# A causal mask added by TensorE, a reordered second attention and a taller bias product in a four-layer hybrid

## The chip, the cores and the metric

The kernel runs on all 8 cores of one Trainium2 chip. Each core works on its own 2 images of a batch of 16, and the cores exchange nothing. The time is that of the slowest core, in microseconds (us) on the device. In the profile PE is TensorE, DVE is VectorE, ACT is ScalarE and POOL is GpSimd.

## The reference

Four layers follow each other on x of (16, 96, 16, 16); only the shapes of one core's two images stand here.

```python
# 1 a row recurrence (LSTM over the 16 rows of an image), then a skip
for r in range(16):
    s = conv1d(h, w_s2s) + conv(x, w_i2s * mask)[row r]
    o, f, i, g = split(sigmoid(s), 4);  c = f * c + i * g;  h = o * tanh(c)
x = x + conv1x1(h_rows, w_skip * mask) + b_skip
# 2 two 16x16 reflection chains applied to the group-normalised image
x = x + Av-and-Ah-product(group_norm(x))
t = tokens(x)                                  # 256 tokens of 96 channels per image
for layer in range(2):                         # 3, 4: attention, then experts
    n = layer_norm(t)
    q, k, v = n @ Wq, n @ Wk, n @ Wv           # 6 heads of 16
    w = softmax(where(causal, q @ k.T * scale, -inf))
    t = t + (w @ v) @ Wo + bo
    n = layer_norm(t)
    share = softmax(n @ gate_w + gate_b), the top 2 of 4 kept and normalised
    t = t + sum_e share_e * (gelu(n @ w1_e + b1_e) @ w2_e + b2_e)   # hidden 384
```

## The kernel before

The five engines have queues written out by hand; every wait is on a counting semaphore. Most products run in a two-part form: an operand is rounded (the "high" part) and the rest (the "low" part) is subtracted and multiplied separately.

**Recurrence.** Row r goes TensorE (`hidden_gates`), ScalarE (gate sigmoids, L370 to L376), VectorE (`i_kept`, L1024, a scan, L1027), ScalarE (tanh), VectorE (two writes of `hid`), and TensorE again. Beside it stand: on TensorE the input gates of the next row, skip products (`skip`), and in rows 10 to 15 `select` (three small products), `transpose_image`, `map_sums` and `mix` of the second stage; on ScalarE the rounding of the weights (`round_weights`, in the rows that ROUND_ROWS names, each waiting for its load); on VectorE `beside_gates(r)`: reflections (`reflect_dot`, `reflect_add`: the 16 reflections of the second stage, two a row in rows 2 to 9), skip additions, low parts of the weights. The loads are issued on SP in the order lstm, const, att 0, ffn 0, att 1, ffn 1.

**Attention.** The images b = 0 and 1 are worked on in turn. `project_qk` makes queries and keys of two heads at a time (j = 0, 1, 2); ScalarE and VectorE split them (`round_qk`, `split_qk`). `scores` makes plain scores with a mask, VectorE takes their block maxima (`reduce_scores`, `make_shift`), TensorE transposes the maxima (`transpose_shift`) and ScalarE copies them (`copy_shift`). `shifted_scores` makes the transposed scores, keys on the partitions, less the shift; ScalarE takes their exponential (`exp`), one head at a time, into probs_T. GpSimd then writes zeros over the masked half of the two diagonal blocks of each head (`causal`, L314 and L316), and only then may `weighted_values` (L752, three heads at a time) multiply them with the values. `copy_pv`, `transpose_pv`, `normalise_heads`, `transpose_heads`, `copy_heads` and `project_heads` follow. The plain scores' mask is a product of two constant tiles, 64 rows high (L706). GpSimd also computes the powers that the layer norms (`rstd`) and gates wait for, from the same queue.

**Experts.** Twelve steps i per image (four experts, three parts): `expert_hidden` makes three products of 256 columns, ScalarE the gelu, `expert_out` two products with four passes of 96 columns. At the first part of each expert the bias is put into the bank first, as a product of 2 rows: `ones_r` [2, 128] by `b2_split` [2, 2 x 96] (L813). The second layer's first attention steps for image 0 stand among the last steps of image 1 in the first expert layer.

`keep_warm` issues products of a zero tile, 512 columns each, whose result nobody reads (L527).

## Time and profile before

| | us |
|---|---|
| median of 3 runs | 173.05 (172.77 to 174.04) |
| the profiled execution | 174.6 |
| its span, slowest core (core 4) | 172.9 |
| its span, fastest core (core 5) | 164.7 |
| busy on core 4: TensorE, VectorE, ScalarE, GpSimd | 152.0, 93.6, 82.3, 32.4 |

The span goes from the first to the last instruction of a core; 1.7 us of the profiled execution lie outside the slowest core's. On core 4 the recurrence ends near 44, the first attention begins near 54 and the first expert layer near 80, the second attention near 115 and the second expert layer near 142 us.

### The profile page before, as it was taken

The numbers are of one execution on the slowest core, as the hardware profiler recorded it, in microseconds if no ns is written. First come the engines' busy times: TensorE is split into PE (matmuls) and PEld (weight loads), VectorE is DVE, ScalarE is ACT, GpSimd is POOL, SyncE is SP. The second block draws the span as 40 slices with busy tenths as digits, with TensorE's granted clock in tenths as the row PEclk, the third lists the DMA queues.
The fourth block names the chain that finished last, engine by engine and source line by source line (L and its number), as shares of the span: only waits on it lengthen the run. The fifth ranks groups of instructions, "written<-read, shape, count | busy, mean of one in ns | idle before, by whom it ended". The sixth has DMA issues, their size and how long they took to land.

```text
span 172.9 us, 3618 instructions; the slowest of 8 cores (164.7 to 172.9 us)
## 1 busy us (share of the span) xinstructions
PE 152.0 (88%) x1375; PEld 123.4 (71%) x1375; DVE 93.6 (54%) x363; ACT 82.3 (48%) x222; POOL 32.4 (19%) x85
## 2 busy tenths in 40 slices
PE   6368677899986998888999999899799999999993
PEld 4267566776645886655889998686676668889981
DVE  2477678555666597823485775554471221842521
ACT  3144664653742557391644456412814804553541
POOL 7420000000013005345210500004220343013000
PEclk9955555555555699999999999755975569999998
DMA  4999800000000000000000000000000000000001
GB/s 114 243 299 313 312 18 6 0 4 0 0 0 2 0 4 0 2 4 0 0 0 4 0 2 4 0 0 2 0 4 0 0 0 0 4 0 0 0 4 46
DMA packets 1377, 6.00 MB, mean 35 GB/s; under 512 B 176, under 2 KB 400, under 8 KB 1104
## 3 DMA queue, kind: packets, MB, share of 16 engines
q1 hardware_dynamic: 1200, 5.54, 10.7%
q10 hardware_dynamic: 160, 0.23, 0.5%
q8 instruction: 11, 0.18, 0.4%
q14 instruction: 6, 0.05, 0.1%
HBM read 5.57 MB, written 0.20 MB: 33 GB/s over the span
## 4 chain that ended last, share of the span: by engine, by line
PE 70%; DMA 9%; DVE 8%; ACT 5%; POOL 3%; issue 3%; SPq 1%; DVEq 0%
PE psum L817 14%; DMA ffn_w<-in_ffn 9%; PE psum L798 4%; PE psum L527 4%; PE psum L752 4%; PE psum L802 3%; PE psum L799 3%; PE psum L560 3%; PE psum L813 3%; PE psum L588 3%; PE psum L667 2%; PE psum L741 2%; PE psum L671 2%; PE psum L668 2%; ACT probs_T L443 2%
## 5 line engine op out<-in xcount | busy, mean ns | idle before, releaser
L460 ACT ACTIVATE act_h<-psum,ffn_w 128x256 f32<-128x256 f32 x48 | 22.5, 474 | 23.0 <-PE psum L802 23.0
L817 PE MATMUL psum<-ffn_w,act_h 128*128 128x96 f32 x192 | 30.4, 286 | 0.0
L817 PEld LDWEIGHTS psum<-ffn_w,act_h 128*128 128x128 f32 x192 | 26.0, 197 | 1.7
L560 PE MATMUL psum<-hid,lstm_w 112*48 112x32 f32 x120 | 10.4, 270 | 8.1 <-DVE hid L1041 7.9
L798 PE MATMUL psum<-xh,w_high 128*128 128x256 f32 x48 | 17.3, 361 | 0.2
L560 PEld LDWEIGHTS psum<-hid,lstm_w 112*48 112x48 f32 x120 | 8.5, 184 | 11.9 <-DVE hid L1039 9.5
L527 PE MATMUL psum<-idle 128*128 128x512 f32 x31 | 13.8, 586 | 1.5 <-DVE idle L926 1.5
L1112 DVE TENSOR_REDUCE blk_max<-psum 128x6 f32<-128x768 f32 x12 | 11.2, 952 | 5.4 <-PE psum L706 5.4
L802 PE MATMUL psum<-xl,w_high 128*128 128x256 f32 x48 | 13.6, 284 | 0.0
L428 ACT ACTIVATE neg_high<-psum,const 112x256 fp32r<-112x256 f32 x24 | 10.0, 477 | 7.5 <-PE psum L671 7.5
L799 PE MATMUL psum<-xh,w_low 128*128 128x256 f32 x48 | 13.5, 280 | 0.0
L308 POOL TENSOR_TENSOR ln_rstd<-ln_var,half_neg 128x2 f32<-128x2 f32 x8 | 6.0, 745 | 38.4 <-DVE ln_var L1089 38.3
L1191 DVE SCALAR_TENSOR_TENSOR tok<-psum,gate,tok 128x96 f32<-128x96 f32 x28 | 7.6, 312 | 10.1 <-PE psum L817 10.0
L443 ACT ACTIVATE probs_T<-psum 128x384 f32<-128x384 f32 x24 | 10.2, 500 | 4.1 <-PE psum L741 4.0
L1105 DVE TENSOR_TENSOR qk_split<-psum,neg_high 112x512 fp32r<-112x512 f32 x12 | 8.3, 690 | 6.6 <-ACT neg_high L428 6.5
L544 PE MATMUL psum<-image,lstm_w 96*48 96x32 f32 x128 | 10.6, 261 | 1.2 <-DVE lstm_w L933 1.2
L527 PEld LDWEIGHTS psum<-idle 128*128 128x128 f32 x31 | 8.0, 276 | 4.0 <-DVE idle L926 1.5
L544 PEld LDWEIGHTS psum<-image,lstm_w 96*48 96x48 f32 x128 | 9.2, 186 | 2.0 <-DVE lstm_w L933 2.0
L314 POOL TENSOR_TENSOR wait_carrier<-half_neg 128x1 f32<-128x1 f32 x24 | 5.1, 214 | 29.2 <-ACT probs_T L443 29.2
L546 PE MATMUL psum<-image,lstm_w 96*48 96x30 f32 x128 | 10.5, 259 | 0.0
L563 PE MATMUL psum<-hid,lstm_w 112*48 112x32 f32 x120 | 10.4, 268 | 0.0
L798 PEld LDWEIGHTS psum<-xh,w_high 128*128 128x128 f32 x48 | 9.2, 191 | 1.5 <-issue 1.4
(170 smaller groups left out, 348.0 us busy)
## 6 DMA issues: line engine op xcount, KB each, us to landing
ffn_w<-in_ffn SPq DMA_DIRECT2D x2, 1544.0 KB, 17.1
att_w<-in_att SPq DMA_DIRECT2D x2, 432.0 KB, 12.3
const<-in_const SPq DMA_DIRECT2D x1, 761.5 KB, 8.6
lstm_w<-in_lstm SPq DMA_DIRECT2D x1, 252.4 KB, 6.1
lstm_w<-in_lstm SPq DMA_DIRECT2D x1, 252.0 KB, 4.5
image<-in_x ACTq DMA_DIRECT2D x1, 192.0 KB, 4.7
out<-out_sb SPq DMA_DIRECT2D x2, 96.0 KB, 1.7
vecs<-in_vecs ACTq DMA_DIRECT2D x1, 34.0 KB, 5.8
```

Of the source, the lines that this page charges most:

```text
L443: nc.scalar.activation(probs_T[:, b, h, :], own_bank(b, SCORES[h // 2][h % 2])[:, 0:3 * HALF], ACT.Exp, scale=QK_SCALE[l]).then_inc(exp_do ...
L460: nc.scalar.activation(act_h[:, b, i % 3, :], own_bank(b, HIDDEN[i % 2])[:, 0:T], ACT.Gelu, bias=part(ffn_w[l], FFN_AT, "b1")[:, i:i + 1]) ...
L527: mm(bank[at][:, 0:n], idle[:, 0:HALF], idle[:, 0:n], start=True, stop=True)
L544: mm(gate_out(r, q), wi[:, 1, q, :], x, start=True, stop=False, skip_group_check=True)
L546: last = mm(gate_out(r, q)[:, :, 1:W], wi[:, 0, q, :], x[:, :, 0:W - 1], start=False, stop=False, skip_group_check=True)
L560: mm(gate_out(r, q), ws[:, 1, q, :], hid[:, r, :, 2:W + 2], start=False, stop=False, skip_group_check=True)
L563: last = mm(gate_out(r, q), ws[:, 0, q, :], hid[:, r, :, 0:W], start=False, stop=True, skip_group_check=True)
L798: mm(out, w1_high[l][:, w], xh[:, cols], start=True, stop=False)
L799: mm(out, w1_low[l][:, w], xh[:, cols], start=False, stop=False)
L802: mm(out, w1_high[l][:, w], xl[:, cols], start=False, stop=True).then_inc(h_mm[b], 1)
L817: last = mm(out[:, t, :], act_h[:, b, i % 3, t * HALF:(t + 1) * HALF], part(ffn_w[l], FFN_AT, "w2")[:, i * C:(i + 1) * C], start=False, st ...
L1112: nc.vector.tensor_reduce(blk_max[:, b, 2 * j:2 * j + 2, :], pair, AX.X, ALU.max).then_inc(s_max[b], 1)
```

## The change

- **Mask.** `causal` on GpSimd goes, with its semaphore. `shifted_scores` adds four products of a new constant tile `mask_a` and `mask_t`, 64 rows high, between the scores and the shift. `weighted_values` waits for `exp` alone. Four more ScalarE copies and two GpSimd memsets make `mask_a`.
- **Attention order.** First layer: `scores(1, 1)` and `shifted_scores(0, 1)` change places, and on ScalarE `copy_pv(0)` goes behind `copy_shift(1)`. Second layer: all three `shifted_scores` and all six `exp` of image 0 come before the projections of image 1, both `weighted_values` right behind these, idle products stand between the rest, and ScalarE no longer takes exponentials between the roundings. On VectorE the last low part of the expert weights moves ahead of a reduction in both layers.
- **Bias product.** `ones_r` and `b2_split` become 128 rows high, with zeros in rows 2 to 127 of `b2_split`. Its roundings and splits move from the first attention into rows 10, 14 and 15.
- **Rows.** The weights are rounded in rows 3, 4 and 6 to 13 instead of 2 to 8 and 10 to 12; the reflections stand in rows 3 to 9 (three in rows 3 and 4, two in the others); the skip groups change and their product is 112 rows high; the selections are spread over rows 10 and 11, the first image transposes move to row 9; `map_sums` sums the three small row tiles (48 columns) and VectorE forms the outer product (`separate_sums`); the mix is done in halves in rows 12 to 15.

```diff
...
-SKIP_ROWS = ((0, 4), (4, 8), (8, 12), (12, 15), (15, 16))
-STAT_ROWS = ((0, 12), (12, 15), (15, 16))
+SKIP_ROWS = ((0, 4), (4, 8), (8, 11), (11, 15), (15, 16))
+STAT_ROWS = ((0, 11), (11, 15), (15, 16))
...
-        b2_split = sb("b2_split", [2, LAYERS, NE, C], F32R)
-        ones_r = sb("ones_r", [2, HALF], F32R)
+        b2_split = sb("b2_split", [ROWS, LAYERS, NE, C], F32R)
+        ones_r = sb("ones_r", [ROWS, HALF], F32R)
...
-        SETUP_N = 14
+        SETUP_N = 17
-        REFL_ROWS = range(2, 2 + H // 2)
+        REFL_PLAN = (None, None, None, (0, 3), (3, 6), (6, 8), (8, 10), (10, 12), (12, 14), (14, 16)) + (None,) * 6
-        ROUND_ROWS = ((2, 4), (7, 10))
+        ROUND_ROWS = ((3, 6), (9, 11))
...
-            def causal(l, b, h):
-                pool.wait_ge(exp_done[b], NH * l + h + 1)
-                at = NH * b + h
-                nc.gpsimd.tensor_tensor(wait_carrier[:, at:at + 1], half_neg[:, 0:1], half_neg[:, 0:1], ALU.mult)
-                blocks = probs_T[:, b, h, :].rearrange("p (a t) -> p a t", a=3)[:, 0:3:2, :]
-                nc.gpsimd.affine_select(out=blocks, in_=blocks, compare_op=ALU.is_ge, fill=0.0, base=0,
-                                        pattern=[[0, 2], [1, HALF]], channel_multiplier=-1).then_inc(causal_done[b], 1)
...
-                for h in range(NH):
-                    causal(l, 0, h)
-                for h in range(NH):
-                    causal(l, 1, h)
-                    if h == 2:
-                        rstd(2 * l + 1, 0)
+                rstd(2 * l + 1, 0)
...
-                if r == 10:
+                if r == 11:
-                if r == 11:
+                if r == 10:
-                if r == 14:
-                    act.wait_ge(ones_mm, 1)
-                    nc.scalar.activation(mix_ones[:], bank[ONES_BANK][0:C, 0:T], ACT.Copy).then_inc(ones_copied, 1)
...
+                to = slice(0, G1) if half else slice(G1, HALF)
+                nc.scalar.activation(mask_a[rows, 1 - half, to], causal[rows, at:at + G1], ACT.Copy)
+                nc.scalar.activation(mask_a[rows, half, :], causal[rows, :], ACT.Copy)
...
                         exp(l, 0, h)
+                    copy_v(l, 1)
+                    copy_shift(l, 1)
+                    copy_pv(l, 0)
                 else:
-                    round_qk(l, 1, 0)
-                    exp(l, 0, 2)
-                    exp(l, 0, 3)
-                    round_qk(l, 1, 1)
-                    round_qk(l, 1, 2)
-                    exp(l, 0, 4)
-                    exp(l, 0, 5)
-                copy_v(l, 1)
-                copy_pv(l, 0)
-                copy_shift(l, 1)
+                    for j in range(NJ):
+                        round_qk(l, 1, j)
+                    copy_pv(l, 0)
+                    copy_v(l, 1)
+                    copy_shift(l, 1)
+                    copy_heads(l, 0)
                 for h in range(NH):
                     exp(l, 1, h)
-                    if h == 3:
+                    if l == 0 and h == 3:
                         copy_heads(l, 0)
...
-                    exp(l + 1, 0, 0)
-                    exp(l + 1, 0, 1)
+                    for h in range(NH):
+                        exp(l + 1, 0, h)
...
-                   hid[0:FEAT, r0 + 1:r1 + 1, :, 1:W + 1], start=True, stop=True).then_inc(skip_mm, 1)
+                   hid[:, r0 + 1:r1 + 1, :, 1:W + 1], start=True, stop=True).then_inc(skip_mm, 1)
...
-            def mix(k, b):
+            def mix(k, b, at=0, n=T):
-                if k == 0 and b == 1:
+                if k == 0:
+                    pe.wait_ge(spatial_done, TB)
+                if k == 0 and b == 0:
-                last = mm(bank[MIX_BANK[b]][0:C, 0:T], image_T[:, k, b, :], spatial[:, k, :],
-                          start=k == 0, stop=k == TB - 1, skip_group_check=True)
+                last = mm(bank[MIX_BANK[b]][0:C, at:at + n], image_T[:, k, b, :], spatial[:, k, at:at + n],
+                          start=k == 0 and at == 0, stop=k == TB - 1, skip_group_check=True)
-            def map_sums(k):
-                pe.wait_ge(spatial_done, TB)
-                last = mm(bank[ONES_BANK][0:C, 0:T], ones[:], spatial[:, k, :], start=k == 0, stop=k == TB - 1)
-                if k == TB - 1:
-                    last.then_inc(ones_mm, 1)
+            def select_rows(k):
+                last = mm(bank[REFL_BANK][:, k * W:(k + 1) * W], select[:, k, :], refl[:], start=True, stop=True)
+                if k == 2:
+                    last.then_inc(refl_mm, 1)
+            def map_sums():
+                pe.wait_ge(refl_copied, 1)
+                sums = bank[ONES_BANK][0:C, 3 * W:5 * W]
+                mm(sums, ones[:], refl_rows[:, 0:2, :].rearrange("p k w -> p (k w)"), start=True, stop=False,
+                   skip_group_check=True)
+                mm(sums[:, W:2 * W], ones[:], refl_rows[:, 2, :], start=False, stop=True, skip_group_check=True
+                   ).then_inc(ones_mm, 1)
...
+                if r == 9:
+                    pe.wait_ge(skip_add, 2)
+                    pe.wait_ge(const_loaded, 16)
+                    transpose_image(0)
-                    pe.wait_ge(const_loaded, 16)
-                    for k in range(3):
-                        last = mm(bank[REFL_BANK][:, k * W:(k + 1) * W], select[:, k, :], refl[:], start=True, stop=True)
-                    last.then_inc(refl_mm, 1)
+                    select_rows(0)
+                    select_rows(1)
-                    pe.wait_ge(skip_add, 2)
-                    pe.wait_ge(refl_copied, 1)
-                    transpose_image(0)
+                    select_rows(2)
+                if r == 12:
+                    map_sums()
-                    pe.wait_ge(img_copied, 1)
-                    map_sums(r - 12)
+                    mix(0, 1, (r - 12) * HALF, HALF)
-                    mix(0, r - 14)
+                    mix(0, 0, (r - 14) * HALF, HALF)
...
+                for half_block in range(2):
+                    for a in range(2):
+                        rows = slice(G1 * a, G1 * (a + 1))
+                        diagonal = out[a][:, 0:3 * HALF].rearrange("p (k s) -> p k s", k=3)[
+                            :, 0:3:2, half_block * G1:(half_block + 1) * G1]
+                        mm(diagonal, mask_a[rows, half_block, :],
+                           mask_t[rows, 0, 0:G1].unsqueeze(1).to_broadcast([G1, 2, G1]), start=False, stop=False,
+                           skip_group_check=True)
...
-                pe.wait_ge(causal_done[b], NH * l + NT * (g + 1))
-                if g == 0:
-                    pe.wait_ge(exp_done[b], NH * l + 3)
+                pe.wait_ge(exp_done[b], NH * l + NT * (g + 1))
...
-                    mm(out, ones_r[:], b2_split[:, l, e, :].unsqueeze(1).to_broadcast([2, TB, C]), start=True, stop=False,
+                    mm(out, ones_r[:], b2_split[:, l, e, :].unsqueeze(1).to_broadcast([ROWS, TB, C]), start=True, stop=False,
...
                     shifted_scores(l, 0, 0)
+                    scores(l, 1, 1)
                     shifted_scores(l, 0, 1)
-                    scores(l, 1, 1)
                     scores(l, 1, 2)
                     shifted_scores(l, 0, 2)
+                    weighted_values(l, 0, 0)
+                    project_v(l, 1)
+                    weighted_values(l, 0, 1)
+                    transpose_shift(l, 1)
+                    transpose_pv(l, 0)
+                    shifted_scores(l, 1, 0)
+                    shifted_scores(l, 1, 1)
+                    transpose_heads(l, 0)
+                    shifted_scores(l, 1, 2)
+                    project_heads(l, 0)
                 else:
-                    shifted_scores(l, 0, 1)
-                    project_qk(l, 1, 0)
-                    project_qk(l, 1, 1)
-                    project_qk(l, 1, 2)
-                    shifted_scores(l, 0, 2)
+                    for j in range(NJ):
+                        project_qk(l, 1, j)
+                    weighted_values(l, 0, 0)
+                    weighted_values(l, 0, 1)
                     scores(l, 1, 0)
+                    keep_warm(HIDDEN[0], 3)
                     scores(l, 1, 1)
-                weighted_values(l, 0, 0)
-                if l:
+                    transpose_pv(l, 0)
+                    keep_warm(HIDDEN[0], 1)
                     scores(l, 1, 2)
-                project_v(l, 1)
-                weighted_values(l, 0, 1)
-                transpose_shift(l, 1)
-                transpose_pv(l, 0)
-                shifted_scores(l, 1, 0)
-                shifted_scores(l, 1, 1)
-                transpose_heads(l, 0)
-                shifted_scores(l, 1, 2)
-                project_heads(l, 0)
+                    project_v(l, 1)
+                    keep_warm(HIDDEN[0], 2)
+                    transpose_shift(l, 1)
+                    transpose_heads(l, 0)
+                    shifted_scores(l, 1, 0)
+                    shifted_scores(l, 1, 1)
+                    project_heads(l, 0)
+                    shifted_scores(l, 1, 2)
                 weighted_values(l, 1, 0)
...
                     shifted_scores(l + 1, 0, 0)
-                    keep_warm(NBANKS + HIDDEN[1], 4)
+                    shifted_scores(l + 1, 0, 1)
+                    keep_warm(NBANKS + HIDDEN[1], 3)
+                    shifted_scores(l + 1, 0, 2)
+                    keep_warm(NBANKS + HIDDEN[1], 3)
                     transpose_tokens(2 * l + 2, 1)
...
+            def separate_sums():
+                dve.wait_ge(ones_mm, 1)
+                copy(map_sum[:], bank[ONES_BANK][0:C, 3 * W:5 * W]).then_inc(sums_copied, 1)
+                dve.wait_ge(sums_copied, 1)
+                across, down = map_sum[:, 0:W], map_sum[:, W:2 * W]
+                stt(mix_ones[:].rearrange("c (h w) -> c h w", h=H), down.unsqueeze(2).to_broadcast([C, H, W]),
+                    1.0 / HALF, across.unsqueeze(1).to_broadcast([C, H, W]), ALU.mult, ALU.mult).then_inc(ones_copied, 1)
...
                     dve.wait_ge(lstm_loaded, 16)
-                    tt(wskip, wskip, part(lstm_w, LSTM_AT, "mskip", slice(0, FEAT)), ALU.mult).then_inc(masked_w, 1)
+                    tt(wskip[0:FEAT, :], wskip[0:FEAT, :], part(lstm_w, LSTM_AT, "mskip", slice(0, FEAT)), ALU.mult).then_inc(masked_w, 1)
+                if r == 2:
                     dve.wait_ge(refl_step, 1)
                     nc.vector.tensor_reduce(refl_coef[:], refl_square[:], AX.X, ALU.add).then_inc(refl_step, 1)
                     dve.wait_ge(refl_step, 2)
                     nc.vector.reciprocal(refl_coef[:], refl_coef[:]).then_inc(refl_step, 1)
-                if r in REFL_ROWS:
-                    reflect_dot(2 * r - 4)
-                    reflect_add(2 * r - 4)
-                    reflect_dot(2 * r - 3)
+                if REFL_PLAN[r]:
+                    first, end = REFL_PLAN[r]
+                    for j in range(first, end - 1):
+                        reflect_dot(j)
+                        reflect_add(j)
+                    reflect_dot(end - 1)
                 for g in range(len(SKIP_ROWS) - 2):
                     if SKIP_ROWS[g][1] == r - 1:
                         add_skip(g)
                 if r == 10:
                     low_part(0, 0, 0)
+                    dve.wait_ge(setup, SETUP_N)
+                    copy(ones_r[:], ones_r[:].bitcast(F32)).then_inc(b2_done, 1)
+                    dve.wait_ge(const_loaded, 16)
+                    round_b2(0)
                 if r == 11:
+                    low_part(0, 0, 1)
+                    low_part(0, 1, 0)
+                if r == 12:
                     spatial_map(0)
                     spatial_map(1)
-                if r == 12:
-                    low_part(0, 0, 1)
-                    low_part(0, 1, 0)
                 if r == 13:
                     low_part(0, 1, 1)
+                    separate_sums()
                 if r == 15:
                     low_part(0, 1, 2)
+                    split_b2(1)
                 if r == 14:
                     dve.wait_ge(skip_add, 3)
                     image_stats(0, 0)
                     image_stats(0, 1).then_inc(gn_part, 1)
+                    round_b2(1)
+                    split_b2(0)
...
+                    low_part(0, 1, 3)
-                    low_part(0, 1, 3)
-                    dve.wait_ge(setup, SETUP_N)
-                    copy(ones_r[:], ones_r[:].bitcast(F32)).then_inc(b2_done, 1)
-                    dve.wait_ge(const_loaded, 16)
-                    round_b2(0)
-                    round_b2(1)
-                    split_b2(0)
-                    split_b2(1)
...
+                    low_part(1, 1, 3)
-                    low_part(1, 1, 3)
```

## Rows read from the trace of the kernel before

**Rows 1.** The page's second part: granted TensorE clock in 40 slices of 4.3 us.

```profile
PEclk9955555555555699999999999755975569999998
```

**Rows 2.** All cores: span and mean granted clock, slowest and fastest core.

```profile
core 4: 172.9 us, clock 0.780
core 5: 164.7 us, clock 0.865
```

**Rows 3.** Windows: stretch, length, busy time per engine, granted clock, DMA; core 4, then 5.

```profile
111.00:120.00 9.00, 9.00 (x40) 6.98 (x41) 3.96 (x13) 2.86 (x7) 2.15 (x5) 0.50 0.00 1
...
128.00:141.00 13.00, 13.00 (x68) 8.90 (x68) 3.54 (x14) 5.67 (x12) 3.86 (x13) 0.50 0.01 1
142.00:168.00 26.00, 25.85 (x204) 23.21 (x204) 11.88 (x57) 12.47 (x27) 3.97 (x3) 1.00 0.01 1
...
128.00:141.00 13.00, 11.95 (x91) 8.95 (x91) 5.10 (x25) 7.24 (x17) 5.31 (x14) 1.00 0.00 1
```

**Rows 4.** Timeline of ScalarE, core 5 (start, length, idle before): last gate sigmoid.

```profile
42.91 0.20 ACT L370 ACTIVATE zero_gf<-psum 112x32 f32<-112x32 f32 x1 [1.04 <-PE psum L563]
```

**Rows 5.** Timeline of TensorE, core 4: three steps of an expert layer.

```profile
88.58 0.36 PE L798 MATMUL psum<-xh,w_high 128*128 128x256 f32 x1
...
89.38 0.36 PE L798 MATMUL psum<-xh,w_high 128*128 128x256 f32 x1
...
89.91 0.35 PE L813 MATMUL psum<-b_split,ones_r 2*128 2x192 f32 x1
...
90.66 0.37 PE L798 MATMUL psum<-xh,w_high 128*128 128x256 f32 x1
```

**Rows 6.** Timeline of ScalarE, core 4: gate sigmoids of rows 4, 5, 9, 15; a rounding.

```profile
15.44 0.20 ACT L370 ACTIVATE zero_gf<-psum 112x32 f32<-112x32 f32 x1 [0.61 <-PE psum L563]
...
17.60 0.63 ACT L364 ACTIVATE w_high<-ffn_w 128x512 fp32r<-128x512 f32 x1 [1.10 <-DMA ffn_w<-in_ffn]
18.26 0.20 ACT L370 ACTIVATE zero_gf<-psum 112x32 f32<-112x32 f32 x1
...
27.16 0.20 ACT L370 ACTIVATE zero_gf<-psum 112x32 f32<-112x32 f32 x1 [0.61 <-PE psum L563]
...
43.08 0.20 ACT L370 ACTIVATE zero_gf<-psum 112x32 f32<-112x32 f32 x1 [1.04 <-PE psum L563]
```

**Rows 7.** Timeline of ScalarE, core 7: the same rounding.

```profile
18.06 0.63 ACT L364 ACTIVATE w_high<-ffn_w 128x512 fp32r<-128x512 f32 x1 [2.03 <-DMA ffn_w<-in_ffn]
```

**Rows 8.** Timeline of TensorE, core 4: the three selections after row 10.

```profile
30.32 1.46 PE L624 MATMUL psum<-refl,const 32*128 32x16 f32 x6
```

**Rows 9.** Timeline of VectorE, core 4, row 3: two reflections, then the forget product.

```profile
12.52 0.16 DVE L941 SCALAR_TENSOR_TENSOR refl_prod<-refl,vecs 32x16 f32<-32x16 f32 x1
...
12.99 0.16 DVE L941 SCALAR_TENSOR_TENSOR refl_prod<-refl,vecs 32x16 f32<-32x16 f32 x1
...
13.44 0.19 DVE L1024 TENSOR_TENSOR i_kept<-zero_gf,i_cell 48x32 f32<-48x32 f32 x1 [0.29 <-ACT zero_gf L370]
```

**Rows 10.** Timeline of core 4, first attention: weighted values, and ScalarE's copies after them.

```profile
68.44 0.85 PE L752 MATMUL psum<-probs_T,vals 128*32 128x256 f32 x12 [0.50 <-POOL probs_T L316]
...
70.52 0.85 PE L752 MATMUL psum<-probs_T,vals 128*32 128x256 f32 x12 [0.42 <-POOL probs_T L316]
...
71.42 0.59 ACT L448 ACTIVATE pv_sb<-psum 96x512 f32<-96x512 f32 x1 [0.96 <-PE psum L752]
71.92 0.48 ACT L439 ACTIVATE shift_T<-psum 128x384 fp32r<-128x384 f32 x1
```

**Rows 11.** Timeline of TensorE, core 5, second attention: idle products, and two waits.

```profile
113.42 1.19 PE L527 MATMUL psum<-idle 128*128 128x512 f32 x4
115.75 0.42 PE L656 MATMUL psum<-const,ln_x 128*96 128x128 f32 x2 [1.14 <-DVE ln_x L1094]
...
121.71 0.33 PE L697 MATMUL psum<-qk_split 48*128 48x128 f32 x2 [1.47 <-DVE qk_split L1105]
```

**Rows 12.** Timeline of TensorE, core 5: four mask products of the plain scores.

```profile
119.90 0.34 PE L706 MATMUL psum<-mask_s,mask_t 64*128 64x128 f32 x4
```

26 lines of the change are left out of this document (14 added, 12 removed).

## The prediction

> **What bounds the kernel now.** I read the page first, for the line of the granted TensorE clock: it is low early, full from the fifteenth slice on, and low again in the stretch of the second layer's attention [rows 1]. Then the view of all cores: the slowest core takes 172.9 us, the fastest 164.7, at different mean clocks [rows 2]. The view of windows says where those 8 us lie: on core 4 the clock is at its lower level, 1.2 GHz, for 9 us around the end of the first expert layer and for 13 us in the second attention, and at 2.4 GHz in all of the second expert layer; on core 5 it is at 2.4 GHz in that same attention [rows 3]. The gate sigmoid of the last recurrence row starts at 43.08 on core 4 [rows 6] and at 42.91 on core 5 [rows 4]. From there to the end core 4 needs 172.9 - 43.1 = 129.8 us and core 5 164.7 - 42.9 = 121.8. So one and the same program loses 8.0 us on the slowest core to the clock alone; before the sigmoid the two cores are level. The reader is to see that the time of eight cores is a maximum, and that a fall of the clock on any one of them sets it.
>
> The rest is three kinds of stage. In the expert layers TensorE never waits, so a product more or less there is time more or less. In the recurrence every row is one serial round through TensorE, ScalarE and VectorE, (27.16 - 18.26) / 4 = 2.23 us long [rows 6]; work beside it costs only what does not fit a row's gaps. In the two attentions nobody is full; there the order of each queue decides.
>
> **The bias product.** A step of an expert without it takes 89.38 - 88.58 = 0.80 us, with it 90.66 - 89.38 = 1.28, so it costs 0.48, although its own record is 0.35 [rows 5]. The 0.80 hold seven products of full height, 0.11 each, of 256 and of 96 columns; the new one has 192 columns and the same height, so I give it 0.12. There are 16 (two layers, two images, four experts), all in stretches where TensorE has no gap: 16 x (0.48 - 0.12) = 5.8 us off. Bounds: nothing, if height has no part in the 0.48, and 16 x 0.48 = 7.7, if the new one vanishes beside its neighbours. I take 5.8, since the seven neighbours are the nearest rows. The zeros that the taller operand needs are one more memset on GpSimd at the start, beside the loads.
>
> The Trainium skill speaks against this: in TensorE: Matmul & The Clock Gate, Why this matters for your kernels, it says that a product of 32 rows takes the time of one of 128. By it the new product would also take 0.48 and the term would be 0. The Trainium skill's page TensorEngine Tiling (Array Packing), Key Properties, says that changing the tiling mode drains the engine; by that the 0.48 is a change of mode there and back, and the term stands. The trace bears the second out, as 0.11 for a taller product beside 0.48 shows.
>
> **The recurrence.** ScalarE rounds the first expert weights after row 4 and waits for their load, 1.10 us on core 4 [rows 6] and 2.03 on core 7 [rows 7]; since the next gate sigmoid is queued behind it, row 4 to row 5 takes 18.26 - 15.44 = 2.82 instead of 2.23, a loss of 0.6 on core 4 and more on others. The change puts that rounding after row 6, two rows or 4.5 us later, past the load on both cores: 0.6 off on core 4. Against it: the reflections now come three to a row in rows 3 and 4. A pair of reflection steps takes 12.99 - 12.52 = 0.47 and the row has 0.29 of idle VectorE left before its product [rows 9], so each of the two rows grows by 0.2: 0.4 on. Rows 9 to 15 take 43.08 - 27.16 = 15.9 where six plain rows take 13.4: 2.5 of excess today [rows 6], from the three selections (1.46 [rows 8]), the two map sums, two mixes and the row-12 skip product. The change spreads the selections over rows 10 and 11, makes the map sums from 48 columns in place of 512, and cuts the mix of 256 columns into halves that fit a gap; but VectorE gets a copy of ones, two roundings and two splits of the bias and the outer product of the sums there, in rows 10, 13, 14 and 15, which before stood in the attention. By that count rows 10 to 15 keep some 2.0 of excess. Together -0.6 + 0.4 - 0.5 = -0.7; bounds -1.8 (reflections hidden, excess 1.3) and +0.9 (the VectorE work wholly on the path). The skip products over 112 rows may lose a little; I put them at nothing, as they stand in gaps of the rows. No DMA moves.
>
> **First attention.** The select on GpSimd goes, and with it TensorE's two waits for it, 0.50 and 0.42 [rows 10]. In return four mask products per call of shifted_scores come in: at most 0.34 for four [rows 12], six calls a layer. Most of them stand beside the wait for the shift. But the queue of ScalarE is also turned round: the copy of the weighted values, which before started at 71.42 as soon as they were ready, is now queued behind the copy of the shift of the other image, which started at 71.92 and took 0.48 [rows 10]. With TensorE 0.9 earlier the shift copy runs from 71.0 to 71.5, the copy of the values (0.59) to 72.1, where before it ended at 71.42 + 0.59 = 72.0. The gain is spent in that queue, and two calls with masks then stand ahead of the transposed heads: +0.2. Bounds: -0.9 (all of the waits comes through) and 5 x 0.34 = +1.7.
>
> **Second attention, at the full clock.** TensorE waits 1.14 us for the tokens of image 1 and 1.47 us for the split of its queries [rows 11]. Both go: 2.6. In come eight more idle products (3 + 3 in place of 4, then 3 + 1 + 2), at 1.19 / 4 = 0.30 each at most [rows 11], 2.4, and the masks. The first six now stand ahead of the transposes of image 1's tokens, whose queries are the longer chain, so they aren't free. I take -0.3, since the two nearly cancel; bounds -2.6 and +2.4 + 0.8 = +3.2.
>
> **The clock there.** What the idle products buy is not order but density. The two long holes of TensorE are filled, and in the first attention, where its waits are 0.50 and less [rows 10], the clock is full from the fifteenth slice on [rows 1]. So I expect 2.4 GHz through the second attention: the slowest core gives back its 8.0 us. Bounds: 0, and 8.0.
>
> **The sum.** The profiled execution took 174.6 us, 1.7 beyond its span, and the median of the three runs is 173.05, 1.5 less; as the term for the clock takes that execution's whole loss away, no further shift is needed. 172.9 - 8.0 - 5.8 - 0.7 + 0.2 - 0.3 = 158.3, and 1.7 outside it gives 160.0. Cores differ in when their weights land, and without the clock the slowest of eight is not core 4 but some core half a us behind it: 160.5.
>
> **Rivals.** First, the clock still falls on some core. For: the fall on core 4 before 111 us comes at the end of the first expert layer, where the change leaves TensorE's order as it is, and one of eight cores is enough. Against: no core can now have the hole of 1.47. Price: 8.0 us for the 22 us at the lower level in those two windows, 0.36 per us; a fall of 10 us gives 160.5 + 3.6 = 164.1, one of 18 us 167.0. Chance 0.28.
>
> Second, the bias product keeps its price, because 0.48 is the cost of a product that starts an accumulation or reads a repeated operand, and not of its height. Then the change does not do there what it says. For: all 16 in the trace have two rows, so no row tells height apart from place. Against: other first products of a bank, as the 0.80 step's, show no such hole. 160.5 + 5.8 = 166.3. Chance 0.08. (This is where the first of the Trainium skill's two rules above would lead, TensorE: Matmul & The Clock Gate, Why this matters for your kernels.)
>
> Third, slower than before: the fall at the end of the first expert layer is not made good and lasts into the second. The eight more idle products then cost twice, and an expert step of 0.80 up to 1.6. The point from which it decides: 173.05 - 160.5 = 12.5 us, 8.0 of them the attention, so six steps of the second expert layer at the lower level; all 24 of one image would give 160.5 + 8.0 + 19 = 188. Against it: on core 4 the clock was back at 142 us after the attention [rows 3]. Chance 0.03.
>
> Fourth, more than forecast, below 158.0: the bias product vanishes and the rows of the recurrence get shorter too: 160.5 - 1.9 - 1.1 = 157.5. Chance 0.05.
>
> **How the numbers follow.** My forecast, 158.0 to 162.3, has 0.56, the rivals 0.28, 0.08, 0.03 and 0.05. The range takes in the first two rivals but for the longest falls: 158.0 to 167.0, with some 0.13 left out. About 1% is what a measurement of this kernel can tell from no change, 171.3 to 174.8. Under it lie all but the third rival and the longest falls of the first, two of them on one core, 160.5 + 8.0 with the recurrence at its bound and more: faster 0.95, same 0.02, slower 0.03.
>
> **What the profile after would show.** The bias product at 128 rows, and expert steps with it at 0.92; no DMA wait ahead of the rounding of expert weights; the last gate sigmoid near 42.4; the wait for the split of the queries gone; the granted clock at 1.00 from 60 us to the end on all or nearly all cores, and their spans within 2 us of each other. I am wrong if a core still shows half the clock after 105 us, if steps with the bias stay at 1.28, or if the recurrence ends later than 43.5.

## The result, and the profile after

The changed kernel takes 163.5 us (median of four executions, 162.41 to 163.92) where the kernel before took 173.52 beside it: ratio 0.9426, 95% interval 0.935 to 0.9503. The prediction named 160.5 and a range of 158.0 to 167.0. The time lies in the range, 3.0 above the forecast and just above the forecast case of 158.0 to 162.3. The profiled execution took 162.41 us with a span of 160.6. Ratios leave disturbed executions out, and where half of an experiment's executions are disturbed, the text gives the times of the rest.

First the line of the granted clock on the slowest core, core 7, in slices of 4.0 us. Against [rows 1] the low stretch of the second attention is gone. A short new one, slices 19 and 20, stands in the first attention; the one before it, slice 14, lies in the first projections. The 9s ahead of slice 14 cannot be read as a higher clock than [rows 1] had there: two idle products near 47 us take 1.42 us on core 7, and 1.42 on core 2, whose record reads 0.50 from 44 to 52 us.

```profile
PEclk9999999999999699995699999999999999999999
```

The view of all cores: span and mean granted clock. In [rows 2] 8 us lay between fastest and slowest; now all eight lie between 158.3 and 160.6.

```profile
core 2: 158.3 us, clock 0.849
core 3: 160.1 us, clock 1.000
...
core 7: 160.6 us, clock 0.968
```

Windows of core 7: stretch, length, busy time per engine, granted clock, DMA. The first is the new fall; the second is the second attention, which in [rows 3] stood at 0.50 on core 4. From 82 us to the end of the last expert layer no core's records show less than the full clock.

```profile
72.00:80.00 8.00, 7.94 (x39) 5.34 (x37) 1.76 (x8) 3.80 (x9) 0.69 (x1) 0.57 0.00 0
118.00:131.00 13.00, 12.94 (x130) 9.48 (x128) 7.38 (x19) 7.28 (x17) 0.69 (x1) 1.00 0.00 0
```

The bias product, timeline of TensorE on core 0, second expert layer (start, length). A step without it takes 149.18 - 148.38 = 0.80 us as in [rows 5], one with it 150.09 - 149.18 = 0.91 in place of 1.28.

```profile
148.38 0.36 PE L802 MATMUL psum<-xh,w_high 128*128 128x256 f32 x1
...
149.18 0.36 PE L802 MATMUL psum<-xh,w_high 128*128 128x256 f32 x1
...
149.62 0.25 PE L817 MATMUL psum<-b_split,ones_r 128*128 128x192 f32 x1
...
150.09 0.37 PE L802 MATMUL psum<-xh,w_high 128*128 128x256 f32 x1
```

The recurrence, timeline of ScalarE on core 4: the gate sigmoids of rows 4, 5, 9 and 15 and the first rounding of expert weights, as in [rows 6]. The rounding now follows row 6 and shows no wait for its load. But row 4 to row 5 still takes 17.96 - 15.52 = 2.44, and 41.87 - 26.87 = 15.0 us pass from row 9 to row 15, where 15.9 had passed.

```profile
15.52 0.20 ACT L358 ACTIVATE zero_gf<-psum 112x32 f32<-112x32 f32 x1 [0.62 <-PE psum L550]
...
17.96 0.20 ACT L358 ACTIVATE zero_gf<-psum 112x32 f32<-112x32 f32 x1 [0.62 <-PE psum L550]
...
21.28 0.63 ACT L352 ACTIVATE w_high<-ffn_w 128x512 fp32r<-128x512 f32 x1
...
26.87 0.20 ACT L358 ACTIVATE zero_gf<-psum 112x32 f32<-112x32 f32 x1 [0.50 <-PE psum L550]
...
41.87 0.20 ACT L358 ACTIVATE zero_gf<-psum 112x32 f32<-112x32 f32 x1 [1.16 <-PE psum L550]
```

The first attention on core 4, timelines of TensorE and, after the dots, of ScalarE. Against [rows 10] the two waits for GpSimd are gone. In their place TensorE waits 1.06 us ahead of the transposes of the weighted values: these were computed by 69.95, but their copy starts at 70.92, behind the copy of the shift, which has to wait 0.93 for its own transposes.

```profile
67.58 0.85 PE L756 MATMUL psum<-probs_T,vals 128*32 128x256 f32 x12
...
69.17 0.85 PE L756 MATMUL psum<-probs_T,vals 128*32 128x256 f32 x12
69.95 0.55 PE L713 MATMUL psum<-const,shift 128*128 128x128 f32 x3
71.56 0.55 PE L766 MATMUL psum<-const,pv_sb 96*128 96x96 f32 x4 [1.06 <-ACT pv_sb L436]
...
70.53 0.49 ACT L427 ACTIVATE shift_T<-psum 128x384 fp32r<-128x384 f32 x1 [0.93 <-PE psum L713]
70.92 0.58 ACT L436 ACTIVATE pv_sb<-psum 96x512 f32<-96x512 f32 x1
```

The second attention on core 5, TensorE. Against [rows 11] the waits of 1.14 and 1.47 are gone, and idle products stand where TensorE had waited. Four mask products of the transposed scores take 0.39 with their end, where those of the plain scores took 0.34 [rows 12], and 0.22 from their start to that of the next product.

```profile
111.53 0.96 PE L514 MATMUL psum<-idle 128*128 128x512 f32 x3
...
112.71 0.39 PE L740 MATMUL psum<-mask_t,mask_a 64*128 64x128 f32 x4
112.93 0.39 PE L747 MATMUL psum<-shift_T,neg_sel 64*128 64x384 f32 x2
113.25 0.98 PE L514 MATMUL psum<-idle 128*128 128x512 f32 x3
114.07 0.38 PE L654 MATMUL psum<-const,ln_x 128*96 128x128 f32 x2
...
119.47 0.98 PE L514 MATMUL psum<-idle 128*128 128x512 f32 x3
120.37 0.33 PE L695 MATMUL psum<-qk_split 48*128 48x128 f32 x2
```

Where the time went is read on core 0, which shows no fall of the clock after 60 us in either trace. The third line still holds the early level of the clock; from the fourth on only the work differs. Each line is the distance between two marks of TensorE's timeline (the first line is the start of the last gate sigmoid); the expert stages hold four bias products each, the third line from below none.

| stage on core 0, us | before | after | change |
|---|---|---|---|
| start to the last gate sigmoid | 44.03 | 42.18 | -1.85 |
| to the first query product | 11.44 | 11.60 | +0.16 |
| to the first transpose of the shift | 9.22 | 10.19 | +0.97 |
| to the output projection of image 0 | 10.55 | 11.19 | +0.64 |
| to the gates of the first expert layer | 5.25 | 5.02 | -0.23 |
| first expert layer, image 0 | 14.17 | 12.85 | -1.32 |
| image 1, to the second layer's shift | 18.42 | 17.39 | -1.03 |
| second attention, to the gates | 22.43 | 22.13 | -0.30 |
| second expert layer, image 0 | 14.12 | 12.71 | -1.41 |
| image 1, to TensorE's end | 13.53 | 12.12 | -1.41 |

### The profile page after: what moved, and what is told of

The parts are those of the page before. It is cut to its first block, busy times and chain, and to the rows that moved or that the text cites. A ratio compares the mean times of both kernels' runs of the same rounds, so it can differ in the third digit from the quotient of the medians.

```text
span 160.6 us, 3693 instructions; the slowest of 8 cores (158.3 to 160.6 us)
## 1 busy us (share of the span) xinstructions
PE 142.1 (88%) x1435; PEld 120.3 (75%) x1435; DVE 93.3 (58%) x365; ACT 83.2 (52%) x225; POOL 20.0 (12%) x40
## 4 chain that ended last, share of the span: by engine, by line
PE 67%; DVE 19%; ACT 5%; issue 4%; DMA 2%; DVEq 0%
PE psum L821 11%; PE psum L514 6%; PE psum L802 4%; PE psum L756 4%; PE psum L806 3%; PE psum L803 3%; PE psum L547 3%; DVE i_cell L1062 3%; DMA lstm_w<-in_lstm 2%; PE psum L665 2%; PE psum L747 2%; PE psum L669 2%; PE psum L731 2%; PE psum L740 2%; ACT cell_tanh L366 2%
## 5 line engine op out<-in xcount | busy, mean ns | idle before, releaser
L821 PE MATMUL psum<-ffn_w,act_h 128*128 128x96 f32 x192 | 27.9, 271 | 0.0
L821 PEld LDWEIGHTS psum<-ffn_w,act_h 128*128 128x128 f32 x192 | 25.0, 191 | 0.1
L514 PE MATMUL psum<-idle 128*128 128x512 f32 x39 | 15.8, 530 | 1.5 <-DVE idle L942 1.5
L514 PEld LDWEIGHTS psum<-idle 128*128 128x128 f32 x39 | 8.8, 246 | 3.9 <-DVE idle L942 1.5
L531 PE MATMUL psum<-image,lstm_w 96*48 96x32 f32 x128 | 11.1, 268 | 0.6 <-DVE lstm_w L949 0.6
L533 PE MATMUL psum<-image,lstm_w 96*48 96x30 f32 x128 | 11.1, 266 | 0.0
L531 PEld LDWEIGHTS psum<-image,lstm_w 96*48 96x48 f32 x128 | 9.7, 194 | 1.3 <-DVE lstm_w L949 1.3
L358 ACT ACTIVATE zero_gf<-psum 112x32 f32<-112x32 f32 x16 | 3.2, 199 | 13.3 <-PE psum L550 10.9
```

Of the source, the lines that this page charges most:

```text
L514: mm(bank[at][:, 0:n], idle[:, 0:HALF], idle[:, 0:n], start=True, stop=True)
L531: mm(gate_out(r, q), wi[:, 1, q, :], x, start=True, stop=False, skip_group_check=True)
L533: last = mm(gate_out(r, q)[:, :, 1:W], wi[:, 0, q, :], x[:, :, 0:W - 1], start=False, stop=False, skip_group_check=True)
L821: last = mm(out[:, t, :], act_h[:, b, i % 3, t * HALF:(t + 1) * HALF], part(ffn_w[l], FFN_AT, "w2")[:, i * C:(i + 1) * C], start=False, st ...
```

## The experiments

**The bias product at 2 rows.** All else as in the changed kernel.

```diff
-mm(out, ones_r[:], b2_split[:, l, e, :].unsqueeze(1).to_broadcast([ROWS, TB, C]), ...
+mm(out, ones_r[0:2, :], b2_split[0:2, l, e, :].unsqueeze(1).to_broadcast([2, TB, C]), ...
```

> The changed kernel with the bias product back at 2 rows; all else as changed. If the height of the product is what cost 0.48 (theory): each of the 16 expert steps with it is longer by 0.33 to 0.36, so 163.5 + 5.3 to 5.8 = 168.8 to 169.3, ratio to the kernel before 0.973 to 0.976, and the steps read 1.28 again. If its place as the first product of a bank or its repeated operand is the cause (rival): steps as in the changed kernel, 163.5. In between would say that height has only a part in it.

Measured: 168.43 us, ratio 0.9655 (0.9557 to 0.9753), 4.9 above the changed kernel and 0.4 below the range expected. The steps read 1.28 again. The traced execution is the slowest of the four, 170.44: cores 5, 6 and 7 lose the clock in the first attention. Core 0 does not. On core 0 the four stages with bias products are longer by 1.32, 1.06, 1.44 and 1.43, together 5.25. So height is the cause, and the change saves 5.2 us there.

**The bias product at 64 rows.** The same edit with 64 for 2, in values_first (below).

> values_first (161.5) with the bias product 64 rows high. The step with a bias read 1.28 us at 2 rows and 0.89 to 0.92 at 128. If a change of the height class between neighbours of 128 rows is what costs (theory): about as at 2 rows, 1.15 to 1.28, kernel 164.5 to 167. If the time falls evenly with height (rival 1): near the middle, 1.05 to 1.10, 163.5. If only the lowest products pay (rival 2): 0.89 to 0.92, 161.5.

Measured: 166.1 us in two executions, ratio 0.9613 (0.9563 to 0.9663), 4.6 above values_first. In the two others one or two cores took 171.1 to 171.4 and the time was 173.1 to 173.2; these have no trace, and the cause stays open. TensorE of the traced execution, core 0:

```profile
151.28 0.36 PE L802 MATMUL psum<-xh,w_high 128*128 128x256 f32 x1
...
151.81 0.35 PE L817 MATMUL psum<-b_split,ones_r 64*128 64x192 f32 x1
152.09 0.69 PE L821 MATMUL psum<-ffn_w,act_h 128*128 128x96 f32 x4
152.56 0.36 PE L802 MATMUL psum<-xh,w_high 128*128 128x256 f32 x1
```

The step takes 152.56 - 151.28 = 1.28, as with 2 rows. 32 times the rows change nothing, the last doubling takes 0.37 off. So what is paid is the step out of the height of the neighbours and back, not the work. The weight loads show both ways: at 64 rows the load of the bias product and that of the product behind it start with their products, at 151.81 and 152.09; at 128 rows they start 0.12 and 0.09 ahead of them (149.50 and 149.62). The Trainium skill, TensorEngine Tiling (Array Packing), Key Properties, says that changing the tiling mode drains the engine; these two runs agree.

**The copy of the values first.** One edit on ScalarE's queue in the first layer.

```diff
                     copy_v(l, 1)
+                    copy_pv(l, 0)
                     copy_shift(l, 1)
-                    copy_pv(l, 0)
```

> The changed kernel with one edit on ScalarE's queue in the first layer: the copy of the weighted values stands ahead of the copy of the other image's shift again. Theory (the queue ate the gain): TensorE's wait of 1.06 us ahead of the transposes of the weighted values falls to 0.4 to 0.6, the first attention ends 0.4 to 0.9 us earlier, 162.6 to 163.1. Rival 1 (the exponentials of image 1 are what ScalarE is late with, and they only wait longer for their shift): no gain or up to 0.3 lost, 163.5 to 163.8. Rival 2: the hole of 1.06 is also what lets the clock of a core fall at 72 us; then no core shows a fall there, and another 1 us comes off the slowest core, down to 161.6.

Measured: 161.47 us (160.94 to 161.68), ratio 0.9272 (0.92 to 0.9343). Core 4, TensorE and then ScalarE:

```profile
70.24 0.55 PE L713 MATMUL psum<-const,shift 128*128 128x128 f32 x3
71.01 0.55 PE L766 MATMUL psum<-const,pv_sb 96*128 96x96 f32 x4 [0.23 <-ACT pv_sb L436]
...
70.36 0.59 ACT L436 ACTIVATE pv_sb<-psum 96x512 f32<-96x512 f32 x1 [0.47 <-PE psum L756]
70.86 0.48 ACT L427 ACTIVATE shift_T<-psum 128x384 fp32r<-128x384 f32 x1
```

From the shift's transposes to those of the values it is 0.77 to 0.79 us in place of 1.61: the queue had eaten 0.84 on every core. The rest of the 2.0 us, some 1.2, goes by this count to the clock: no core falls here, and core 7 reads 1.00 in the stretch that had read 0.57. Theory and second rival hold together.

```profile
71.00:79.00 8.00, 7.62 (x60) 5.20 (x61) 2.52 (x11) 4.92 (x11) 0.70 (x2) 1.00 0.00 0
```

**Only four idle products.** Order and masks as changed, the idle products of the second attention cut to the four of the kernel before.

```diff
-                    keep_warm(NBANKS + HIDDEN[1], 3)
+                    keep_warm(NBANKS + HIDDEN[1], 4)
                     shifted_scores(l + 1, 0, 2)
-                    keep_warm(NBANKS + HIDDEN[1], 3)
...
-                    keep_warm(HIDDEN[0], 3)
...
-                    keep_warm(HIDDEN[0], 1)
...
-                    keep_warm(HIDDEN[0], 2)
```

> The changed kernel with the idle products of the second attention cut to the four that the kernel before had; order and masks as changed. Theory of the prediction (the idle products hold the clock): one or more cores fall to the lower level in the second attention again, 3 to 8 us on the slowest core, 166.5 to 171.5. Rival (the new order and the end of the two long waits is enough): the clock stays at 1.00 from 80 us to the end on all cores, and what lay on the path of the eight products comes off: 0 to 2.2 us, 161.3 to 163.5.

Measured: 165.74 us (165.61 to 166.24), ratio 0.9527 (0.9438 to 0.9616). Cores 0, 5 and 6 fall in the second attention; core 5 (windows, then TensorE):

```profile
117.00:123.00 6.00, 5.85 (x69) 4.73 (x68) 3.88 (x6) 3.00 (x7) 0.00 (x0) 1.00 0.01 3
124.00:134.00 10.00, 9.79 (x56) 7.16 (x57) 2.48 (x13) 5.25 (x11) 0.69 (x1) 0.52 0.00 0
```

```profile
116.53 0.37 PE L665 MATMUL psum<-xh,qkv_high 128*112 128x256 f32 x1 [0.87 <-ACT xh L407]
```

The theory holds: without the idle products the new order does not keep the clock, though its longest wait ahead of the fall in that stage is 0.87 us, well under the 1.47 of [rows 11]. On core 1, which does not fall, the way from the second layer's shift to the end takes 45.71 us in place of 46.98: on the path the eight products cost 1.27. The price is paid on every core, the fall on some; the time is that of the slowest. Core 3 falls too, but in the first attention: from its shift to the gates it takes 20.03 us, where the others take 16.0 to 16.2.

**Idle products in the old order.** The kernel before with nine more of them and nothing else.

```diff
                     shifted_scores(l, 0, 2)
+                    keep_warm(NBANKS + TOK, 5)
                     scores(l, 1, 0)
...
-                    keep_warm(NBANKS + HIDDEN[1], 4)
+                    keep_warm(NBANKS + HIDDEN[1], 8)
```

> The kernel before with nothing changed but nine more idle products in the second attention: eight in place of four ahead of the wait of 1.14 us, and five in the hole of 1.47 us. Theory of the prediction (the idle products alone hold the clock, whatever the order): no core falls from 105 us to 150 us, the slowest core loses the 8.0 us of the clock, 165 to 166 us. Rival (the new order is needed too, since other waits of that attention are left): one or more cores fall again, 168 to 173 us.

Measured: 167.5 us in two executions, cores from 164.0 to 165.8, against 173.32 before. In the traced one no core falls between 60 and 160 us, and on core 0 the way from the second layer's shift to the output projection is 17.22 us, 17.19 before: in the old order the products fill waits and cost nothing. In the two other executions one or two cores took 168.8 to 169.0 at a mean clock of 0.966, and the time was 170.6 to 170.7, within the rival's range; these have no trace, and whether it is the same fall stays open. So where no core falls, the idle products alone win 5.8 of the 8.0 that the clock cost, without the masks and the order; the time expected was 1.5 to 2.5 lower, and that they hold the clock in every execution is not shown.

**Three idle products ahead of the first transposes.** Into the wait of 2.44 us in which VectorE normalizes the first tokens.

```diff
+            keep_warm(3, 3)
             transpose_tokens(0, 0)
             transpose_tokens(0, 1)
```

> The changed kernel with three idle products in the wait of 2.44 us ahead of the first transposes of tokens, where VectorE normalizes. Theory (the changed kernel reaches its first projections while TensorE is still at the lower level, and part of what the recurrence gained is paid there: 11 to 18 of the projection's 18 products of image 0 at 0.21 us instead of 0.12, in the kernel before 8 to 18): with the hole filled the clock rises sooner, up to 18 products and the scores by 0.1 each, 0.8 to 2.2 us off, 161.3 to 162.7. Rival (the moment of the rise does not hang on this hole): 163.5, and up to 0.5 more if the products overrun the wait.

Measured: 162.76 us (161.87 to 163.73), ratio 0.9333 (0.9238 to 0.9429), not told apart from the changed kernel. Cores 6 and 7 run the query and key products of image 0 at 0.12 us from the fourth of the 18 on, the other six still have 11 to 18 of them at 0.21. Neither theory nor rival as stated: the wait matters, but 1.1 us of it were left. Cores 4, 5 and 7 lose the clock in the first attention, whose queue is as in the changed kernel, and the slowest, core 5, is one of them.

**Five of them**, with the copy of the values first.

> The changed kernel with the copy of the values first (values_first, 161.5) and five idle products in the wait of 2.45 us ahead of the first transposes of tokens, where three had left 1.1 us open and had two of eight cores at 2.4 GHz from the first projection on. Theory (TensorE's work without a break raises the clock): with the hole closed most cores reach the projections at 2.4 GHz, 0 to 6 of 18 products at 0.21 us, and the slowest core gains 1 to 2 us: 159.5 to 160.5. Rival (the rise comes at a moment that hangs on something earlier, and two of eight was chance): cores as before between 9 and 18 slow products, 161.0 to 161.9.

Measured: 159.5 us (159.13 to 159.66), ratio 0.916 (0.913 to 0.9189). On all eight cores the products of that stage stand 0.12 us apart from the fourth on; the first three, 0.18 to 0.21 apart, do so on every core. Core 0 in the changed kernel, and then in this one:

```profile
52.56 1.14 PE L654 MATMUL psum<-const,ln_x 128*96 128x128 f32 x4 [2.44 <-DVE ln_x L1129]
53.78 0.53 PE L665 MATMUL psum<-xh,qkv_high 128*112 128x256 f32 x1
...
57.31 0.42 PE L666 MATMUL psum<-xh,qkv_low 128*112 128x256 f32 x1
57.52 0.42 PE L669 MATMUL psum<-xl,qkv_high 128*112 128x256 f32 x1
```

```profile
49.62 1.73 PE L514 MATMUL psum<-idle 128*128 128x512 f32 x5
52.37 0.91 PE L654 MATMUL psum<-const,ln_x 128*96 128x128 f32 x4 [1.03 <-DVE ln_x L1130]
53.35 0.34 PE L665 MATMUL psum<-xh,qkv_high 128*112 128x256 f32 x1
...
55.44 0.28 PE L666 MATMUL psum<-xh,qkv_low 128*112 128x256 f32 x1
55.56 0.27 PE L669 MATMUL psum<-xl,qkv_high 128*112 128x256 f32 x1
```

The last two products of the stage start 57.52 - 57.31 = 0.21 us apart in the one and 0.12 in the other. From the first query product to the shift it is 62.06 - 53.35 = 8.7 us, 10.19 in the changed kernel and 9.22 before on this core, where 8 of the 18 had been slow.

**Reflections as before.** In values_first, the coefficients made in row 1 and two reflections to a row.

```diff
-REFL_PLAN = (None, None, None, (0, 3), (3, 6), (6, 8), (8, 10), (10, 12), (12, 14), (14, 16)) + (None,) * 6
+REFL_PLAN = (None, None) + tuple((2 * k, 2 * k + 2) for k in range(8)) + (None,) * 6
...
-                if r == 2:
                     dve.wait_ge(refl_step, 1)
```

> values_first with the reflections as in the kernel before: coefficients made in row 1, two reflections to a row in rows 2 to 9. Theory (row 2 to 3 takes 2.60 since its scan, 0.66 us in place of 0.28, runs beside GpSimd's scaling of the vectors, and rows 3 and 4 take 2.44 for their third reflection): the three rows go back to 2.23, and the sixteen sigmoids end 0.8 us sooner, 160.7 for the kernel. Rival 1 (what was moved out of row 1 waits there instead, for the vectors' load or for GpSimd): row 1 to 2 takes 2.6 to 2.7 again as on five cores of the kernel before, and the gain is 0.4, 161.1. Rival 2 (recurrence gains are lost to the clock in the first projections): sigmoids end sooner, total 161.5.

Measured: 160.45 us (159.88 to 160.86), ratio 0.9211 (0.9164 to 0.9257), 1.0 below values_first. The sixteen sigmoids take 35.4 to 35.7 us from first to last, 35.7 to 36.4 in the changed kernel and in values_first, 0.6 less than in the latter on the mean of the cores; the rest of the 1.0 was not taken apart. Row 2 to 3 had been the dearest from row 1 to row 9, 2.60, and the reason is in the changed kernel's VectorE and GpSimd rows of core 0:

```profile
11.33 0.66 DVE L1062 TENSOR_TENSOR_SCAN i_cell<-zero_gf,i_kept 48x64 f32<-48x64 f32 x1
...
11.23 0.61 POOL L299 TENSOR_TENSOR refl_vecs<-vecs,refl_coef 32x256 f32<-32x256 f32 x1
```

The scan takes 0.28 in every other row of that stretch; here it starts inside GpSimd's product and ends 0.15 after it. The Trainium skill, SBUF — State Buffer, Who interferes with whom, says that a VectorE instruction with two inputs in SBUF contends with a GpSimd instruction that reads SBUF, and that the later one is blocked; the row agrees. The first rival is there too, on cores 0, 1 and 5 alone: 2.51 to 2.82 for row 2.

**The mask back on GpSimd.** In values_first, the selects and the waits for them as in the kernel before, no mask products on the transposed scores.

```diff
-                for half_block in range(2):
-                    for a in range(2):
...
-                        mm(diagonal, mask_a[rows, half_block, :], ...
...
-                pe.wait_ge(exp_done[b], NH * l + NT * (g + 1))
+                pe.wait_ge(causal_done[b], NH * l + NT * (g + 1))
```

> values_first with the causal mask of the transposed scores back on GpSimd and the mask products of TensorE out; order, queues and idle products as changed. Theory of the prediction (the waits of 0.50 and 0.42 us in the first attention are the mask's price, four mask products take 0.22 each call): the first attention ends 0.3 to 0.9 us later, the second about level, since the exponentials of image 0 are early there; 161.8 to 162.5. Rival (the mask products cost as much as the waits): 161.2 to 161.7. A second rival: the waits are holes again and let the clock of some core fall at 72 us, 163 to 165.

Measured: 160.61 us (160.45 to 161.85), ratio 0.9242 (0.919 to 0.9294), 0.9 below values_first, where 0.3 to 1.0 above was expected. The intervals of the two ratios overlap, so the stages decide. Windows of core 0 from the second layer's shift to the gates, this kernel and then values_first:

```profile
109.08:130.75 21.67, 20.31 (x167) 14.33 (x165) 10.74 (x30) 12.00 (x28) 7.73 (x26) 1.00 0.01 1
```

```profile
109.64:131.78 22.14, 21.52 (x190) 15.64 (x189) 10.31 (x30) 11.99 (x28) 1.39 (x2) 1.00 0.00 1
```

The second attention is 0.47 shorter without the mask products. The first is 0.20 longer from its shift to the gates (15.37 against 15.17 us on this core), with one wait of 0.35 for the select left. The theory falls.

**Three idle products in place of six** in the middle of the second attention, in values_first.

```diff
-                    keep_warm(HIDDEN[0], 3)
+                    keep_warm(HIDDEN[0], 2)
...
-                    keep_warm(HIDDEN[0], 1)
...
-                    keep_warm(HIDDEN[0], 2)
+                    keep_warm(HIDDEN[0], 1)
```

> values_first with three idle products in the middle of the second attention (2, 0 and 1) in place of six (3, 1 and 2); the two groups of three at the end of the first expert layer stay. Theory (the six cost 1.1 us on the path, and half of them hold the clock): 0.5 us off, 160.9 to 161.1, clock at 1.00 to the end. Rival (the clock needs all of them): one or more cores at the lower level from 122 us, 3 to 5 us more, 164 to 166.

Measured: 160.96 us (160.53 to 161.31), ratio 0.9246 (0.9212 to 0.9279). No core falls, and on core 0 the second attention takes 21.63 from shift to gates against 22.14: 0.51 for three products, as the theory had it.

**All together**, with the mask on TensorE and on GpSimd.

> The changed kernel with four edits together: copy of the values first, five idle products ahead of the first transposes, reflections as before, three idle products in place of six in the second attention. Theory (the gains lie in different stages and add, 1.6 + 2.0 + 0.9 + 0.5): 158.0 to 158.6. Rival (with fewer idle products, or another phase, a core falls again): 160 to 162.

> The same with the causal mask on GpSimd and no mask products on TensorE. Theory (in the new order GpSimd's selects are hidden but for the first attention, and the mask products lie on the path of the second): 0.3 to 0.9 below best_tensor_masks, 157.4 to 158.0. Rival (with the mask products gone TensorE is idler in the second attention and a core falls): 160 to 163. Second rival: level with it, within 0.3.

Measured: 158.56 us (158.17 to 158.77), ratio 0.9173 (0.9139 to 0.9208), and 158.14 (157.62 to 158.19), ratio 0.9145 (0.9112 to 0.9179). The four edits give 4.9, where the expectation added up 5.0 and the single runs 5.5. The second time lies just above its expected range. Between the two places of the mask the intervals overlap, but on all eight cores the way from the second layer's shift to TensorE's end is 0.5 to 0.6 shorter with the mask on GpSimd, and the first attention from its shift to the gates is level, 15.3 us in both. The faster, all cores:

```profile
core 1: 156.4 us, clock 1.000
...
core 4: 154.9 us, clock 0.997
```

This version takes 5.4 us less than the changed kernel. It undoes three pieces of the change (the order of the two copies, the reflections, the mask), halves a fourth (the idle products inside the second attention) and adds one that neither kernel has (those ahead of the first transposes).

## Why the prediction was right, and where it was wrong

**The clock in the second attention, -8.0: right in its mechanism, 0.6 too large.** All cores hold it; without the idle products three of eight lose it though the order is the new one; with them alone the old order holds it too, in the traced execution. The long waits of [rows 11], on which the prediction's case against its first rival rested, are not needed for a fall: it comes without them too. The size came from core 4 less core 5, taken as the attention's alone. But from the first query product to the first transpose of the shift core 4 needed 10.14 us and core 5 9.53, since 18 and 11 of the first 18 products ran at the lower level. This 0.6 the change does not give back: on the cores of the changed kernel 11 to 18 of them are slow, and that way takes 9.5 to 10.3 us. Cores 0, 5 and 7, which had 8 to 11 slow products before, reach this stretch sooner and pay up to 1.0 of the recurrence's gain there. [Rows 1] show the low level in those slices; the prediction did not ask what it would do to an earlier start.

**The bias product, -5.8: right, 0.6 too large.** The step with it went from 1.28 to 0.91, by 0.37, where 0.36 was given. But in the stretch where image 1's expert steps interleave with the next layer's projections, four of them bring 1.06 and not 1.48: the premise that all 16 lie where TensorE has no gap missed. In sum 5.2. The second rival is out, by both heights that were tried.

**The recurrence, -0.7: near in sum on core 4, not in its parts.** On core 4 the row times give 36.08 - 36.97 = -0.9, on the others -0.1 to -2.0, and the last sigmoid starts at 41.87, where 42.4 was named. The excess of rows 9 to 15 fell from 2.5 to 1.6, the prediction had 2.0. Rows 3 and 4 grew by 0.2 each as given. Not seen was the third cost, 0.36 in row 2, which the delayed coefficients bring by GpSimd; undoing both takes 0.6 off the rows and 1.0 off the time.

**The first attention, +0.2: the size nearly right, the consequence missed.** From its shift to the gates core 0 needs 0.64 - 0.23 = 0.41 more. The queue of ScalarE did what the prediction read from it: the two waits of 0.92 go and 0.84 comes back, as the copy of the values starts 0.97 us after the shift's transposes and in values_first 0.12. But the sum stopped at the copy. It did not say that TensorE then stands in one piece, 1.06 us, ahead of the transposes of the values.

**That wait is the step that failed: the clock in the first attention.** The prediction argued that this attention keeps its clock, "where its waits are 0.50 and less", and put the first rival's fall at the end of the first expert layer. A clock does fall, but here, after the longer wait that the new queue makes. The four traces with this queue show the wait of 1.06 on all 32 cores, and 8 of them fall there; in the ten traces without it, the kernel before among them, that wait is 0.22 to 0.23 and none of 80 cores falls there. The wait lets a core fall; which one does is not shown. It costs core 7 2.6 us from image 1's shift to the gates (12.58 against 9.99 on core 2). In the three other executions one or two cores end at 161.2 to 162.1 and the rest at 158.1 to 160.3; these have no trace, but with the order of the copies undone no core of four executions is above 159.9. So the first rival was right in kind, wrong in place, and cheaper than its 3.6.

**The sum.** From 160.5 to 163.5: 1.2 for the fall in the first attention, 0.6 to 0.7 for the early level of the clock, 0.6 for the bias, 0.2 for the first attention's work; the last 0.3 to 0.4 was not taken apart, 0.16 of it on core 0 is the way from the last sigmoid to the first query product. The second attention's own term, -0.3, is measured at -0.30; inside it the mask products cost 0.47 and the eight idle products 1.27, so by that count the order alone brings 2.0. The prediction had set 2.6 against up to 2.4 and the masks, so that the sum came out is in part luck. Rival three, slower, and rival four, below 158, did not come. (In the third, the 24 steps priced as one image's are those of both images, twelve each.) None of the signs of being wrong came: no core is at half the clock after 105 us, the steps left 1.28, and the last gate sigmoid starts at 41.1 to 42.8. The spans lie 2.3 us apart, where 2 was named.

## What to carry to other kernels

When a wait is taken out, follow the next two instructions of every queue behind it, and ask of each copy whether its producer stands before or after the copy's reader; a gain that moves a stage earlier also moves it into the level of the clock that holds then. A small product between taller ones was charged here for the change of height on the way in and on the way out, so try padding it to its neighbours. Idle products belong where TensorE waits anyway: in a wait they cost nothing, in the path 0.17 us each here.

## What was not expected of the hardware

A fall of the clock followed a single wait of 1.06 us on core 7, while seven cores with the same wait kept the clock; without the added idle products it came on core 5 with no wait over 0.87 us ahead of it in that stage. Products of 2 and of 64 rows cost the same 0.48 between neighbours of 128, one of 128 rows 0.11. The granted clock on record is not the whole story: core 0 reads 1.00 over its whole span while its products at 57 us stand 0.21 apart, and 0.12 in the run where the wait was filled; their spacing tells the level. A VectorE scan went from 0.28 to 0.66 us beside a GpSimd product.
